# Batch 0's fourth v, one h0 residual and one row sum move from the prologue into steps 0 and 1

**Trace summary.** One profiled execution on the slowest core, in us unless ns is written; L12 is line 12 of the kernel. 1 busy time (PEld: TensorE's weight loads), 2 busy tenths in 40 slices (PEclk: granted clock), 3 DMA queues, 4 the chain that ended last, 5 costly groups with the idle time before them and its releaser, 6 DMA issues.

```text
span 715.5 us, 12497 instructions
## 1 busy us (share of the span) xinstructions
PE 699.8 (98%) x4230; PEld 621.5 (87%) x4230; DVE 454.1 (63%) x1132; ACT 475.4 (66%) x864; POOL 461.9 (65%) x429
## 2 busy tenths in 40 slices
PE   5998999999999999999999999999999999999997
PEld 5886988989988898888988888898888989888897
DVE  6997666756766666665766756676666754735432
ACT  5678767676766667676676676767776676745443
POOL 5968676676666766576676666766677575653443
PEclk9999999999999999999999999999999999999999
DMA  9996655066542466344662555425755145300101
GB/s 227 251 214 149 175 126 142 31 148 148 148 118 58 120 148 179 87 102 116 155 159 60 118 146 146 127 56 124 188 131 140 38 116 121 85 5 1 30 24 36
DMA packets 99711, 83.93 MB, mean 117 GB/s; under 512 B 8768, under 2 KB 91968, under 8 KB 99648
## 3 DMA queue, kind: packets, MB, share of 16 engines
q1 hardware_dynamic: 98464, 82.35, 47.1%
q10 hardware_dynamic: 1184, 0.79, 0.4%
HBM read 74.71 MB, written 8.39 MB: 116 GB/s over the span
## 4 chain that ended last, share of the span: by engine, by line
PE 89%; ACT 1%; DVE 1%; issue 1%; POOL 0%; DVEq 0%; ACTq 0%
PE att L937 8%; PE att L935 8%; PE att L936 8%; PE agg L935 8%; PE agg L937 8%; PE agg L936 8%; PE bank_s L935 7%; PE bank_s L937 7%; PE bank_s L936 7%; PE bank_t L935 6%; PE bank_t L937 6%; PE bank_t L936 6%; PE bank_t L1113 2%; ACT h L535 0%; DVE xs L739 0%
## 5 line engine op out<-in xcount | busy, mean ns | idle before, releaser
L467 POOL TENSOR_TENSOR lo<-pf,hi 128x512 fp32r<-128x512 f32 x128 | 166.1, 1297 | 186.8 <-ACT hi L640 186.6
L401 POOL TENSOR_TENSOR lo<-a_t,hi 128x512 fp32r<-128x512 f32 x124 | 160.5, 1296 | 6.0 <-ACT hi L508 4.9
L907 DVE TENSOR_TENSOR pf<-bank_s,a_t 128x512 f32<-128x512 f32 x118 | 81.3, 689 | 103.9 <-ACT bank_s L627 103.3
L937 PE MATMUL att<-v_hi,lo 128*128 128x258 f32 x512 | 144.4, 282 | 0.0
L935 PE MATMUL att<-v_hi,hi 128*128 128x258 f32 x512 | 144.2, 282 | 0.0
L936 PE MATMUL att<-v_lo,hi 128*128 128x256 f32 x512 | 144.1, 281 | 0.0
L627 ACT ACTIVATE bank_s<-bank_s,gk 128x512 f32<-128x512 f32 x118 | 77.9, 660 | 87.8 <-PE bank_s L937 86.6
L640 ACT ACTIVATE hi<-pf 128x512 fp32r<-128x512 f32 x128 | 80.8, 631 | 65.2 <-DVE pf L907 61.5
L936 PEld LDWEIGHTS att<-v_lo,hi 128*128 128x128 f32 x512 | 96.5, 189 | 4.3
L935 PEld LDWEIGHTS att<-v_hi,hi 128*128 128x128 f32 x512 | 96.3, 188 | 4.3
L937 PEld LDWEIGHTS att<-v_hi,lo 128*128 128x128 f32 x512 | 96.7, 189 | 0.0
(11 more groups left out here) (181 smaller groups left out, 1456.5 us busy)
## 6 DMA issues: line engine op xcount, KB each, us to landing
rows<-in_adj_dram SPq DMA_DIRECT2D x124, 256.0 KB, 4.7
nat<-in_adj_dram SPq DMA_DIRECT2D x240, 128.0 KB, 2.7
xs<-in_x_dram SPq DMA_DIRECT2D x60, 128.0 KB, 4.0
out_dram<-xs SPq DMA_DIRECT2D x60, 128.0 KB, 2.4
rows<-in_adj_dram SPq DMA_DIRECT2D x6, 128.0 KB, 3.7
xs<-in_x_dram SPq DMA_DIRECT2D x4, 64.0 KB, 2.7
xs<-in_x_dram ACTq DMA_DIRECT2D x4, 64.0 KB, 2.9
rows<-in_adj_dram ACTq DMA_DIRECT2D x2, 128.0 KB, 3.5
```

What stands on the lines that cost most here:

```text
L401: pool.tensor_tensor(lo[:, adj_buf(n)], a_t[:, n % RING], hi[:, adj_buf(n)], ALU.subtract).then_inc(a_lo_ready, 1)
L467: pool.tensor_tensor(lo[:, w], pf[:, t % 2], hi[:, w], ALU.subtract).then_inc(p_lo_ready, 1)
L907: dve.tensor_tensor(pf[:, t % 2], score_bank(b, t), a_t[:, (TILES * b + t) % RING], ALU.mult).then_inc(p_ready, 1)
L937: return pe.matmul(dst, l_lo, r_hi, start=False, stop=stop)
```

**Old kernel.**

| what | before |
|---|---|
| time, median of 3 runs | 717.38 us (717.12 to 717.55) |
| profiled execution's own time | 717.26 us |
| its span | 715.5 us |
| TensorE matmul busy | 699.8 us (98%) |
| VectorE, ScalarE, GpSimd busy | 454.1, 475.4, 461.9 us (63, 66, 65%) |
| TensorE on the chain that ended last | 89% |
| a row sum on ScalarE (L502), mean of 60 | 1045 ns |
| granted TensorE clock | 1.00 |

**Task.**

```python
h = relu(layernorm(x))
x = x + (adj @ (h @ W0 + b0)) / adj.sum(-1, keepdims=True)      # layer 0
h = relu(layernorm(x))                                          # layer 1
q, k, v = h @ Wq.T + bq, h @ Wk.T + bk, h @ Wv.T + bv
w = adj * exp(q @ k.T)
x = x + (w / w.sum(2, keepdims=True)) @ v
```

**Modification.** The products and conversions of `("v", 0, 3)` leave the prologue on TensorE, ScalarE and VectorE, and stand at position 2 of step 0. VectorE's `h0_split(1, 3)` goes from the end of the prologue behind the transposes of step 0. ScalarE's `row_sums(1, 0)` goes from the prologue to step 1, and with it the issue of `load_nat(1, 2)`, which reuses its buffer. Nothing else is changed: the same products are computed in the same buffers, and `bank_free` still has `("h", 0, 2)` wait for `v_lo_ready` of 4.

```diff
@@ -28,9 +28,10 @@
         (3, 1): ("v", 0, 4), (4, 1): ("v", 0, 5), (4, 3): ("v", 0, 6), (5, 2): ("v", 0, 7)}
 
 
-FIRST = {(0, 1): None, (0, 3): None, (1, 1): ("h", 0, 2), (1, 3): ("h", 0, 3), (2, 2): ("z", 0, 2),
-         (3, 1): ("z", 0, 3), (3, 3): ("v", 0, 4), (4, 1): None, (4, 2): ("v", 0, 5), (4, 3): None,
-         (5, 1): ("v", 0, 6), (5, 2): None, (5, 3): ("v", 0, 7), (6, 1): None, (6, 2): ("y", 1, 0)}
+FIRST = {(0, 1): None, (0, 2): ("v", 0, 3), (0, 3): None, (1, 1): ("h", 0, 2), (1, 3): ("h", 0, 3),
+         (2, 2): ("z", 0, 2), (3, 1): ("z", 0, 3), (3, 3): ("v", 0, 4), (4, 1): None, (4, 2): ("v", 0, 5),
+         (4, 3): None, (5, 1): ("v", 0, 6), (5, 2): None, (5, 3): ("v", 0, 7), (6, 1): None,
+         (6, 2): ("y", 1, 0)}
 LAST = {(1, 3): None, (2, 1): ("z", 0, 2), (2, 2): None, (3, 1): ("z", 0, 3), (3, 3): ("v", 0, 4)}
 
 
@@ -41,7 +42,7 @@
 XB = {11: (2, 0), 13: (2, 1), 1: (1, 2), 5: (1, 3)}
 X1B = {8: (1, 0), 9: (1, 1), 0: (0, 2), 2: (0, 3)}
 
-SUMS_FIRST = {1: [], 2: [(1, 1)]}
+SUMS_FIRST = {1: [(1, 0)], 2: [(1, 1)]}
 H0_FIRST = {0: None, 1: (1, 5)}
 XB_FIRST = {0: (1, 1), 1: None, 2: (1, 2)}
 STATS = {3: (0, 2), 4: (2, 4), 8: (4, 6), 10: (6, 8)}
@@ -338,7 +339,6 @@
             load_nat(1, 0)
             load_nat(1, 1)
             load_rows(6)
-            load_nat(1, 2)
 
             for b in range(B):
                 for t in range(TILES):
@@ -608,12 +608,10 @@
             side_hi(("v", 0, 1))
             adj_hi(17)
             side_hi(("v", 0, 2))
-            side_hi(("v", 0, 3))
             row_sums(0, 7)
             adj_hi(18)
             h0_relu(1, 2)
             h0_relu(1, 3)
-            row_sums(1, 0)
             h0_relu(1, 4)
 
             for b in range(B):
@@ -884,7 +882,7 @@
             g_rest(0, 1)
             transpose_tile(17)
             h0_split(1, 0)
-            for r in range(QT):
+            for r in range(QT - 1):
                 side_lo(("v", 0, r))
             transpose_tile(18)
             h0_split(1, 1)
@@ -892,7 +890,6 @@
             layer0_end(0, 2)
             h0_split(1, 2)
             layer0_end(0, 3)
-            h0_split(1, 3)
 
             for b in range(B):
                 for t in range(TILES):
@@ -915,6 +912,7 @@
                         dve.wait_ge(p_ready, nth(TILES, b, t))
                         transpose_tile(n)
                     if b == 0 and t == 0:
+                        h0_split(1, 3)
                         h0_split(1, 4)
                     side_lo(side_at(b, t, 1))
                     if t in (5, 13) and b + 1 < B:
@@ -1170,7 +1168,6 @@
             side(("v", 0, 0))
             side(("v", 0, 1))
             side(("v", 0, 2))
-            side(("v", 0, 3))
             side(("y", 0, 2))
             side(("y", 0, 3))
             aggregate(16)
```

**After the run.** Run time stayed within half a per cent, up by 0.24%.

The changed kernel is slower by 0.24%: ratio 1.0024, 95% interval 1.0018 to 1.0031. The granted clock is the share of its full clock that TensorE was given. In 16 of the 22 executions its mean was 0.996 or 0.997 and the time 719.16 to 720.15 us; in the other 6 it was 0.999 and the time 717.96 to 718.53 us. The medians lie 2.25 us (0.31%) apart; the ratio, which counts all executions, goes with the means, 719.29 and 717.54 us.

What follows compares the result with a forecast made beforehand. The prediction took TensorE, busy 98% of the span, to bound the kernel. Its terms, -0.8 us for earlier `pf`, +0.8 us given back by the transposes' wait and +0.3 us for the splits, gave 717.7 us, range 716.6 to 718.9.

Steps and rivals of the forecast that it cites:

- within 0.2%: Whole kernel: the outcome that its time changes by no more than 0.2% either way, given a chance of 0.82.
- these 2.7 us: TensorE's three waits around the change: 1.5 us for `pf` of step 0, 0.6 for h, 0.6 for GpSimd's residual.
- the sum: Whole change: -0.8 us taken away, +0.8 us given back, +0.3 us for a second split delay, giving 717.7 us.
- The gain: Step 0: VectorE reaches `pf` 0.8 us earlier, by a v residual (0.46 us) and the h0 split (0.33 us).
- What gives it back: Step 1: transposes wait for the moved v's residual, start at about 62.9, take 0.66 us; `aggregate(19)` starts as before.
- 0.3 us for the splits: VectorE, two splits around step 1's start: a second delay behind GpSimd would cost some 0.3 us in the likely case.
- the strongest way to slower: Both splits wait for GpSimd (0.8 us more), and row sum delays z of step 2 another 0.8 us: 719.0 us.
- The row sum fell into ScalarE's slack: Step 1, ScalarE: the moved row sum's 1 us was to fall into ScalarE's slack.
- The other half of the feared way to slower: Step 1, ScalarE: the row sum holds the second h conversion, so z of step 2 waits another 0.8 us.

**Why the prediction was wrong.**

The forecast was 717.7 us with a range of 716.6 to 718.9, and "within 0.2%" as by far the likeliest; the kernel took 719.62 us against 717.37 before, 0.24% more by the ratio over all executions.

**The main cause.** The change makes the h transposes of step 1 wait 2.6 us in one piece for the residual of the moved v, because v and transposes use one PSUM bank. That wait costs 0.76 us by itself, and behind it TensorE's granted clock falls from 1.00 to a mean of 0.66 over 65 to 70 us, which costs another 1.56 us on unchanged matmuls. Without these 1.56 us the time would have lain inside the range. With only the bank of v changed, so that the transposes no longer wait, the kernel took 717.21 us against 717.59 us before the change. With eight added matmuls that occupy TensorE in that wait, the clock stayed at 1.00 and the time was 718.21 us: only the wait's own part was left.

**The step that failed: "TensorE's work is unchanged, so the change is worth what it takes from or adds to these 2.7 us."** The 2.7 us were TensorE's three waits around the change, and the sum had no term for the clock at which the unchanged work runs. That step holds only at one clock. Before, TensorE waited 1.5, 0.6 and 0.6 us, with work between, and the clock stayed at 1.00; after, it waited 0.4 and 2.6 us there. The idle time grew by 0.3 us in the sum, but most of it came in one piece. With the h0 split put back the waits were 0.7 and 2.1 us, 2.8 us in the sum against 2.7 before the change, and the clock again fell to 0.66. The 0.55 us gap that the moved v leaves in the prologue lies ten microseconds earlier, and the kernel with v in another bank has it too, at a clock of 1.00. That idle time in the step makes the clock fall is shown by the added matmuls; that it has to come in one piece is read from these traces, and no run broke the one wait into several. The level that the clock fell to is the lower of its two, 1.2 GHz: 512-column matmuls started 0.43 us apart in place of 0.23, 258-column ones 0.21 in place of 0.12. It does not fall in every execution: in 6 of 22 the mean clock was 0.999 and the median time 718.04 us, close to the 718.21 us with the wait filled and 1.67 us below the median of the other 16 (719.70). Why it fell in some and not in others is open; none of the 6 was traced.

The Trainium skill, in "TensorE: Matmul & The Clock Gate", Part 1, says that TensorE's clock has two levels and that the gate sets them by how busy the engine has recently been; the trace agrees, with starts 0.23 and 0.43 us apart at the two levels, and the experiment with added matmuls shows the dependence.

**The gain was over-estimated.** Step 0's weights, VectorE's `pf` multiply, were to come 0.8 us earlier. Measured from a common instruction ahead of the change (the first matmul of v 2) they came 0.37 us earlier (59.67 - 49.25 against 59.32 - 48.53). Taking a v residual off VectorE moved the next h0 split under a running GpSimd operation: it took 0.79 us, where it had taken 0.38, so that nearly all of the 0.46 us for the residual was lost and about the split's 0.33 us was left. Taking v off TensorE's prologue gave nothing either: the y behind it starts 1.44 us after that instruction, before 1.43.

**What gives it back was found, but mis-sized.** That the transposes would wait for v's residual was in the sum, with `aggregate(19)` as early as before, plus 0.3 us for the splits. It came 0.76 us later than before. About 0.4 us of that is the missing gain. The splits add about 0.6 us, for which the sum had 0.3: ScalarE's rounding of v was done at 63.40, but VectorE took up v's residual only at 64.00, since its two splits took 2.59 us together, where an undisturbed one takes 0.41. Some 0.3 us comes back because `aggregate(19)` starts 0.38 us behind the start of the transposes, where the sum had 0.66. The first split ends at 62.66, 0.28 us behind the GpSimd operation that ends at 62.38; the second ends at 64.07, 0.27 us behind the next one, which ends at 63.80. So the first half of what the prediction called the strongest way to slower, both splits waiting for GpSimd, did happen. The Trainium skill, in "SBUF — State Buffer", section "Who interferes with whom", says that VectorE and GpSimd share a port pair under an exclusive lock; the trace agrees: the two splits that started beside a running GpSimd operation took 1.18 and 1.49 us, and each ended only behind it.

**What was right.** The row sum fell into ScalarE's slack: from the scores of step 2 to z it takes 2.86 us, before 2.87, and with v put back in the prologue and the row sum left in step 1 the kernel took 717.06 us, against 717.59 before the change. The other half of the feared way to slower, z of step 2 waiting behind the row sum, did not come.

**What to carry to other kernels.**

When work is moved from a prologue into a loop, look first at what its output buffer makes others wait for: here the next user of the PSUM bank stood at the head of the next step, and another bank for one tile took the whole loss away. Idle time on the bottleneck engine is not priced by its sum alone: here three short waits with work between them left the clock at 1.00, and nearly the same idle time, most of it in one piece, cost the clock as well. After a change, compare distances between the same instructions in both traces, and read the granted clock of the stretch behind the longest wait.

**What the runs showed of the hardware that was not expected.**

A single wait of TensorE of 2.1 to 2.6 us was followed by the lower clock in most executions (23 of 30), but not in all, at a price of 1.56 us in both executions that were traced. Three waits of 1.5, 0.6 and 0.6 us were not: of the 30 executions of the kernel before that ran beside the experiments none had a mean clock under 0.998. Eight superfluous matmuls (1.97 us) inside the wait kept the clock at 1.00 and made the kernel 1.0 us faster than the changed one (ratio 1.0010 in place of 1.0024 to the kernel before).

VectorE's split of 128x256 took 0.38 us at its shortest here and 0.41 us undisturbed around the change; two that started beside a GpSimd operation of 1.29 and 1.46 us took 1.18 and 1.49 us, and ended 0.28 and 0.27 us behind that operation.
